# Two attention stages of a long kernel: SyncE's queue in another order, and a band set by GpSimd's selection in place of matmuls

## The chip, the cores and the metric

The kernel runs on one core of one Trainium2 chip. The metric is the device time of one launch in microseconds (us). The engines of the core work side by side, each through its own list of instructions: TensorE (matmuls into PSUM), VectorE, ScalarE, GpSimd, and SyncE, which here only issues DMA transfers. They wait for each other by semaphores.

## What is computed

The program is a chain of eight layers on `x` (32 x 64 tokens of 256 channels). The change touches the two that attend over channels, layer 0 and layer 4 ("stage 0" and "stage 4" of the kernel). Cut to these:

```python
def _L0_xattn_ref(q, k, v, gamma):        # q = layernorm(x), k = v = ctx; 8 heads over S = 64 positions
    qk = jnp.einsum('bhdq,bhdl->bhql', qh, kh) * scale      # 256 x 256 channels for each head
    ret = jnp.einsum('bhql,bhdl->bhdq', softmax(qk), vh)
    return gamma * ret.reshape(B, Dv, Lq)

def _L2_xattn_ref(mask, encodings, w_in, b_in, w_out, b_out, w_ct, b_ct, local_size):   # stage 4
    q, k, v = jnp.split(x @ w_in.T + b_in, 3, axis=-1)
    scores = jnp.einsum('bqhd,bkhd->bhqk', q, k) / jnp.sqrt(d)
    band = jnp.abs(idx[:, None] - idx[None, :]) <= local_size                # local_size = 64
    scores = jnp.where(band[None, None], scores, neg)
    o = jnp.einsum('bhqk,bkhd->bqhd', softmax(scores), v) @ w_out.T + b_out
    y = relu(o) * encodings
    return jnp.einsum('nit,io->not', y, w_ct) + b_ct
```

## The kernel before

All stages run one after the other; each engine has a method per stage. Stage 0 and stage 4 are both `ChannelAttention`. The tokens are cut into `NT` = 16 tiles of 128 rows. A tile holds 16 pairs of batch and head (8 rows each), and each pair has a 256 x 256 matrix of scores.

For accuracy, queries and keys are each split into three bf16 parts. GpSimd's `split` makes the parts (four instructions for a side), SyncE's `store_and_stack` writes them to DRAM (line 500) and reads them back six times for each side, rearranged into the rows of `q_stack` and `k_stack` (line 507, twelve reads of 64 KB per tile: "stack reads"). There are `N_STACK` = 4 stacks. A matmul of a slice of one stack with the other gives scores.

Each score is computed twice. The first products (`score_products`, line 263) go to VectorE, which takes the negated row maxima (line 345). When all 16 of a tile are there, VectorE splits them in three, TensorE transposes them (line 313), VectorE copies the result to `nmaxt` (line 370), and SyncE's `bounce_maxima` writes it to DRAM (line 514) and reads it back into three further rows of the tile's `q_stack` (line 517). The second products (`turned_products`, line 282) use these rows too, so they give the transposed scores with the maximum already subtracted. ScalarE takes their exponentials (line 415) into one of six `probs` buffers, and TensorE multiplies them with the values and with ones (`weighted_values`, line 301).

In stage 4 only a band of 64 channels on each side counts. `width` is 192 instead of 256, and each half of a product is followed by a second matmul that adds the band (0 or -3e38) from a bf16 tile with the identity as weights: line 266 for the first products, line 285 for the second. A weight outside the band is then exp of a very negative number, zero.

All engines go through the same steps `g` (`STEPS`), eight for each tile (`PER_TILE`). Step g = 8t + n has the first products of tile t, pairs 2n and 2n + 1. The second products of a tile come `LAG` = 12 steps after its first ones, and the weighted values 15 steps after. TensorE's order inside a step is fixed: first products, weighted values, turned products, then small work from a table that `background` makes. In that table the splitting of tile t begins 12 steps before its first products, and SyncE's `store_and_stack` for it stands 11 steps before them in stage 0 and 9 in stage 4. The maxima of tile t are turned and sent off in step 8t + 8, four steps ahead of the turned products that need them. In stage 4 the same table places four small products and their follow-up on ScalarE, VectorE and GpSimd.

## Time and profile before

| | |
|---|---|
| runs of the kernel before | 3008.18, 3014.43, 3014.64 us; median 3014.43 |
| the profiled execution | 3008.38 us, of which the span of the profile is 3006.6 |
| busy, share of the span | TensorE matmuls 88%, VectorE 66%, ScalarE 50%, GpSimd 34% |
| stage 0 | 0 to about 340 us |
| stage 4 | 2050 to about 2474 us |

A busy share is a mean over stages whose limits differ. The times below are microseconds from the start of the span. A row of the timeline has the start, the time it took, the engine (PE is TensorE, DVE VectorE, ACT ScalarE, POOL GpSimd, SPq SyncE's queue), the line, the instruction with its output and inputs, and how many in a row; in brackets, how long the engine was idle before and what ended the wait.

### The profile page before, as it was taken

To read this page: it belongs to the slowest core of one execution; us is meant where nothing else is said; L and a number is where in the kernel's file an instruction comes from. 1 tells how busy PE (TensorE), PEld (TensorE's weight loads), DVE (VectorE), ACT (ScalarE), POOL (GpSimd) and SP (SyncE) were. 2 spreads that over 40 slices of the span, in tenths; PEclk is the share of its full clock that TensorE was granted. 3 is DMA by queue.
4 is the path that set the end of the run, shared out by engine and by line. 5 is a ranking of instruction groups with operands and counts; after the bars stand their busy time and mean duration, and the time that the engine had idled before them with its cause. 6 is when DMAs were issued, how large, how long until landed. Compare 5 with 4: busy or idle time off the path is not lost.

```text
span 3006.6 us, 52391 instructions
## 1 busy us (share of the span) xinstructions
PE 2638.4 (88%) x19660; PEld 1604.9 (53%) x19774; DVE 1980.4 (66%) x4370; ACT 1515.6 (50%) x2989; POOL 1028.2 (34%) x1094
## 2 busy tenths in 40 slices
PE   4999897589999999869999999795899974689999
PEld 1555455345555555536666666563676752354556
DVE  7888414799999999765656565456455659754221
ACT  2555312289999999736666666311233335421110
POOL 6220000578888888713323232104111103200000
PEclk9999998899999999979999999796899996789999
DMA  5432000055556655430000000102322310020000
GB/s 124 75 73 52 33 1 20 5 98 115 113 115 117 117 116 110 85 137 1 1 1 1 1 1 1 41 1 47 59 53 55 61 55 4 1 82 1 7 7 15
DMA packets 376540, 150.30 MB, mean 50 GB/s; under 512 B 282688, under 2 KB 370880, under 8 KB 375296
## 3 DMA queue, kind: packets, MB, share of 16 engines
q1 hardware_dynamic: 376288, 146.95, 22.9%
q8 instruction: 156, 2.56, 0.4%
q14 instruction: 96, 0.79, 0.1%
HBM read 58.03 MB, written 15.47 MB: 24 GB/s over the span
## 4 chain that ended last, share of the span: by engine, by line
PE 54%; DVE 24%; DMA 7%; ACT 6%; POOL 3%; issue 3%; SPq 2%; another core or an unknown queue 1%; POOLq 0%; DVEq 0%; ACTq 0%
DVE l_mx L1511 12%; PE psum L990 11%; PE psum L1766 7%; PE psum L1011 7%; ACT l_probs_i L1575 5%; PE psum L301 4%; PE psum L1809 4%; PE psum L1758 4%; PE psum L282 2%; PE psum L1799 2%; PE psum L263 2%; SPq L507 2%; DMA l_max_dram<-l_nmaxt 2%; DVE l_nmax L345 2%; PE psum L1779 1%
## 5 line engine op out<-in xcount | busy, mean ns | idle before, releaser
L1511 DVE TENSOR_REDUCE l_mx<-psum 128x1 f32<-128x512 f32 x1024 | 630.7, 676 | 18.9 <-remote 17.9
L1575 ACT ACTIVATE l_probs_i<-psum,l_mx,l_sq 128x1024 uint8<-128x1024 f32 x512 | 611.5, 1200 | 22.4 <-PE psum L1407 21.4
L1665 POOL CAST l_probs_t<-l_probs_x 128x2048 bf16<-128x2048 uint8 x256 | 484.1, 1892 | 40.9 <-DMA l_probs_x<-l_probs_i 27.2
L415 ACT ACTIVATE l_probs<-psum 128x512 f32<-128x512 f32 (+1 forms) x512 | 250.9, 541 | 374.5 <-PE psum L285 216.6
L345 DVE TENSOR_REDUCE l_nmax<-psum 128x2 f32<-128x512 f32 (+1 forms) x512 | 294.0, 614 | 135.0 <-PE psum L266 107.6
L1420 PEld LDWEIGHTS psum<-l_v_nat,l_probs_t 128*128 128x128 bf16 x4096 | 241.2, 97 | 185.6 <-POOL l_probs_t L1665 10.6
L990 PE MATMUL psum<-l_yT,l_up 128*128 128x512 f32 (+2 forms) x640 | 288.3, 598 | 1.1 <-issue 1.1
L1910 ACT ACTIVATE l_swapped<-psum,l_cols 64x512 f32<-64x512 f32 x256 | 174.9, 683 | 207.5 <-PE psum L1766 204.3
L1420 PE MATMUL psum<-l_v_nat,l_probs_t 128*128 128x16 bf16 x4096 | 245.0, 170 | 7.3 <-POOL l_probs_t L1665 6.8
L1852 DVE SCALAR_TENSOR_TENSOR l_by_cos<-psum,l_cols,l_rope 128x512 f32<-128x512 f32 x128 | 96.1, 751 | 226.2 <-ACT l_swapped L1910 183.0
L263 PE MATMUL psum<-l_k_stack,l_q_stack 96*128 96x256 bf16 (+1 forms) x1024 | 192.8, 273 | 19.2 <-DMA l_k_stack<-l_parts_dram 12.8
L1407 PE MATMUL psum<-l_stack0k,l_stack0q 128*128 128x512 bf16 x512 | 195.8, 382 | 11.1 <-ACT l_probs_i L1575 4.1
L282 PE MATMUL psum<-l_q_stack,l_k_stack 99*128 99x256 bf16 (+1 forms) x1024 | 178.9, 265 | 28.9 <-DMA l_q_stack<-l_max_dram 23.3
L1407 PE MATMUL psum<-l_stack1k,l_stack1q 128*128 128x512 bf16 x511 | 194.6, 381 | 10.3 <-ACT l_probs_i L1575 3.5
L990 PEld LDWEIGHTS psum<-l_yT,l_up 128*128 128x128 f32 (+2 forms) x640 | 119.3, 188 | 151.6 <-issue 145.9
L1399 PE MATMUL psum<-l_stack0k,l_stack0q 128*128 128x512 bf16 x458 | 178.2, 390 | 22.5 <-DMA l_stack0k<-l_kT 14.1
L1970 POOL TENSOR_TENSOR l_q<-l_by_cos,l_swapped 128x512 f32<-128x512 f32 x64 | 81.3, 1270 | 326.3 <-DVE l_swapped L1854 326.3
L1399 PE MATMUL psum<-l_stack1k,l_stack1q 128*128 128x512 bf16 x456 | 177.0, 388 | 6.7 <-DVE l_mx L1511 5.5
L282 PEld LDWEIGHTS psum<-l_q_stack,l_k_stack 99*128 99x128 bf16 x1024 | 90.8, 99 | 123.9 <-issue 77.1
L301 PE MATMUL psum<-l_probs,l_vtm 128*32 128x256 f32 (+1 forms) x2048 | 150.4, 365 | 0.0
L1011 PE MATMUL psum<-l_down,l_hT 128*128 128x256 f32 (+2 forms) x640 | 145.1, 384 | 0.0
L301 PE MATMUL psum<-l_probs,l_ones_m 128*32 128x256 f32 (+1 forms) x2048 | 144.3, 353 | 0.0
(346 smaller groups left out, 4791.3 us busy)
## 6 DMA issues: line engine op xcount, KB each, us to landing
l_q_stack<-l_parts_dram SPq DMA_DIRECT2D x192, 64.0 KB
l_k_stack<-l_parts_dram SPq DMA_DIRECT2D x192, 64.0 KB
l_probs_x<-l_probs_i SPq DMA_TRANSPOSE x256, 2.8
l_parts_dram<-l_parts0q SPq DMA_DIRECT2D x16, 192.0 KB, 2.0
l_parts_dram<-l_parts0k SPq DMA_DIRECT2D x16, 192.0 KB, 4.4
l_parts_dram<-l_parts1q SPq DMA_DIRECT2D x16, 192.0 KB, 2.0
l_parts_dram<-l_parts1k SPq DMA_DIRECT2D x16, 192.0 KB, 4.6
x_res<-x SPq DMA_DIRECT2D x4, 512.0 KB, 5.8
```

Of the source, the lines that this page charges most:

```text
L263: m = e.matmul(o, q_stack[0:MAX_ROW, j, h * P:(h + 1) * P], k_stack[0:MAX_ROW, j, l0:l0 + w], start=True, stop=self.band is None)
L282: m = e.matmul(o, k_stack[0:MAX_ROW + 3, j, h * P:(h + 1) * P], q_stack[0:MAX_ROW + 3, j, l0:l0 + w], start=True, stop=self.band is None)
L301: m = e.matmul(out[32 * g:32 * g + 32, what * D + l0:what * D + l0 + w], lhs, pr[:, g % 2, h * w:(h + 1) * w], start=quad == 0 and h == 0 ...
L345: e.tensor_reduce(self.nmax[i][:, 2 * j:2 * j + 2], self.kit.bank(u % 2)[:, 0:2 * self.width].rearrange("p (h l) -> p h l", h=2), AX.X, AL ...
L990: m = e.matmul(o, self.ups[w][:, ch, i * P:i * P + r], self.yT[:, ch, b * BANK:(b + 1) * BANK], start=ch == 0, stop=ch == DC - 1)
L1011: m = e.matmul(self.kit.bank(6 + t % 2)[:, 0:D], self.hT[b % 2][0:self.rows[k], k, i * P:(i + 1) * P], self.down_w[0:self.rows[k], k, :], ...
L1399: e.matmul(self.kit.bank(u % MAX_RING), self.stacks[h % 2][0][0:KR, t * P:(t + 1) * P], self.stacks[h % 2][1][0:KR, b * BANK:(b + 1) * BAN ...
L1407: m = e.matmul(self.kit.bank(3 + 2 * (u % 2) + b % 2), self.stacks[h % 2][0][0:KR, t * P:(t + 1) * P], self.stacks[h % 2][1][0:KR, b * BAN ...
L1420: m = e.matmul(self.kit.bank(7)[:, t * HD:(t + 1) * HD], self.probs_t[n % RING][:, j, :], self.v_nat[:, j, h * HD:(h + 1) * HD], start=j = ...
L1511: e.tensor_reduce(self.mx[:, n % 4, b:b + 1], self.kit.bank(u % MAX_RING), AX.X, ALU.max).then_inc(s.maximum, 1)
L1575: e.activation(self.probs_i[n % RING][:, half * HALF:(half + 1) * HALF], self.kit.bank(3 + 2 * (u % 2), 2), ACT.Exp, bias=self.mx[:, n % 4 ...
L1665: e.tensor_copy(self.probs_t[n % RING].rearrange("p (c two) n -> p c two n", two=2), pairs).then_inc(s.whole, 1)
```

## The change

Two edits. In SyncE's queue, `store_and_stack` is taken apart: `store` writes both sides' parts without waiting for either to land, and `stack` does the twelve reads. For tiles 0 and 1 the reads still follow their writes; for tile t + 2 they now stand between the write of tile t's maxima and its read-back (`maxima_out`, `stack`, `maxima_in`). This holds for both stages. In stage 4, the turned products lose their band matmuls (the first products keep theirs), and GpSimd's new `mask` sets the weights outside the band to zero with two `affine_select` instructions for each buffer of `probs`; the weighted values wait for `masked` instead of `weights`.

```diff
@@ turned_products
                 m = e.matmul(o, k_stack[0:MAX_ROW + 3, j, h * P:(h + 1) * P], q_stack[0:MAX_ROW + 3, j, l0:l0 + w],
-                             start=True, stop=self.band is None)
-                if self.band is not None:
-                    m = e.matmul(o, self.kit.ident_b, self.band[:, h, l0:l0 + w], start=False, stop=True)
+                             start=True, stop=True)
             m.then_inc(s.turned_scores, 1)
@@ weighted_values
         if h == 0:
-            e.wait_ge(s.weights, NH8 * t + 4 * quad + 4)
+            if self.band is None:
+                e.wait_ge(s.weights, NH8 * t + 4 * quad + 4)
+            else:
+                e.wait_ge(s.masked, PER_TILE * t + 2 * quad + 2)
@@ gpsimd
+    def mask(self, e, t, n):
+        s, m = self.s, PER_TILE * t + n
+        pr = self.probs[m % 6].rearrange("p a (h l) -> p a h l", h=2)
+        low, high = pr[:, :, :, 0:P], pr[:, :, :, BAND:BAND + P]
+        e.wait_ge(s.weights, 2 * m + 2)
+        e.affine_select(low, low, [[0, 2], [-BAND, 2], [1, P]], ALU.is_ge, 0.0, base=BAND, channel_multiplier=-1
+                        ).then_inc(s.lows, 1)
+        e.wait_ge(s.lows, m + 1)
+        e.affine_select(high, high, [[0, 2], [BAND, 2], [-1, P]], ALU.is_ge, 0.0, base=0, channel_multiplier=1
+                        ).then_inc(s.masked, 1)
...
         for g in STEPS:
+            if self.band is not None and g >= LAG:
+                t, n = divmod(g - LAG, PER_TILE)
+                if t < NT:
+                    self.mask(e, t, n)
             for kind, t, phase in self.table[g]:
@@ sync
-    def store_and_stack(self, e, t):
+    def store(self, e, t):
+        s = self.s
+        for side in range(2):
+            e.wait_ge(s.split, 8 * t + 4 * (side + 1))
+            e.dma_start(self.parts_dram[side, t].rearrange("a p d -> p a d"), self.parts[t % 2][side]
+                        ).then_inc(self.out_sems(t % 2)[side], DMA)
+
+    def stack(self, e, t):
         s, i = self.s, t % N_STACK
         for side in range(2):
-            out = self.out_sems(t % 2)[side]
-            e.wait_ge(s.split, 8 * t + 4 * (side + 1))
-            e.dma_start(self.parts_dram[side, t].rearrange("a p d -> p a d"), self.parts[t % 2][side]).then_inc(out, DMA)
-            e.wait_ge(out, DMA * (t // 2 + 1))
+            e.wait_ge(self.out_sems(t % 2)[side], DMA * (t // 2 + 1))
...
                 if kind == "load" and phase == self.store_phase:
-                    self.store_and_stack(e, t)
+                    self.store(e, t)
+                    if t < 2:
+                        self.stack(e, t)
                 elif kind == "maxima" and phase == 1:
-                    self.bounce_maxima(e, t)
+                    self.maxima_out(e, t)
+                    if t + 2 < NT:
+                        self.stack(e, t + 2)
+                    self.maxima_in(e, t)
```

What it makes of SyncE's queue, for one tile in the steady part of either stage. Before (`l_parts_dram<-l_parts` is a part's write, `l_q_stack<-l_parts_dram` and `l_k_stack<-l_parts_dram` are stack reads, the last two rows are the maxima of the tile two before):

```order
L500 DMA l_parts_dram<-l_parts1q 128x3x256
L507 DMA l_q_stack<-l_parts_dram 8x16x256 x6
L500 DMA l_parts_dram<-l_parts1k 128x3x256
L507 DMA l_k_stack<-l_parts_dram 8x16x256 x6
L514 DMA l_max_dram<-l_nmaxt 32x3x128
L517 DMA l_q_stack<-l_max_dram 3x4096
```

The same piece of SyncE's queue after the change:

```order
L517 DMA l_parts_dram<-l_parts1q 128x3x256
L517 DMA l_parts_dram<-l_parts1k 128x3x256
L535 DMA l_max_dram<-l_nmaxt 32x3x128
L529 DMA l_q_stack<-l_parts_dram 8x16x256 x6
L529 DMA l_k_stack<-l_parts_dram 8x16x256 x6
L540 DMA l_q_stack<-l_max_dram 3x4096
```

The maxima's write has moved ahead of all twelve stack reads, and its read-back (line 540) now stands behind all twelve, where it had none directly ahead of it.

GpSimd in stage 4, from the first turned product of a tile on: the splitting of queries and of keys two tiles ahead. Before:

```order
L457 CAST l_parts0q<-l_qk 128x256
L459 TENSOR_TENSOR l_split_tmp<-l_qk,l_parts0q 128x256
L461 CAST l_parts0q<-l_split_tmp 128x256
L463 TENSOR_TENSOR l_parts0q<-l_split_tmp,l_parts0q 128x256
L457 CAST l_parts0k<-l_qk 128x256
L459 TENSOR_TENSOR l_split_tmp<-l_qk,l_parts0k 128x256
L461 CAST l_parts0k<-l_split_tmp 128x256
L463 TENSOR_TENSOR l_parts0k<-l_split_tmp,l_parts0k 128x256
```

The same place after the change, from the tile's first buffer of weights on:

```order
L473 AFFINE_SELECT l_probs<-l_probs 128x4x128
L476 AFFINE_SELECT l_probs<-l_probs 128x4x128
L458 CAST l_parts0q<-l_qk 128x256
L460 TENSOR_TENSOR l_split_tmp<-l_qk,l_parts0q 128x256
L462 CAST l_parts0q<-l_split_tmp 128x256
L464 TENSOR_TENSOR l_parts0q<-l_split_tmp,l_parts0q 128x256
L473 AFFINE_SELECT l_probs<-l_probs 128x4x128
L476 AFFINE_SELECT l_probs<-l_probs 128x4x128
L458 CAST l_parts0k<-l_qk 128x256
L460 TENSOR_TENSOR l_split_tmp<-l_qk,l_parts0k 128x256
L462 CAST l_parts0k<-l_split_tmp 128x256
L464 TENSOR_TENSOR l_parts0k<-l_split_tmp,l_parts0k 128x256
```

A pair of selections, each on 4 x 128 elements of every partition, now stands ahead of each side's splitting, and six more pairs follow until the next tile.

## Rows read from the trace of the kernel before

**Rows 1.** The page: the profiled span.

```profile
span 3006.6 us, 52391 instructions
```

**Rows 2.** Timeline of stage 0, one tile: SyncE's queue, TensorE, VectorE's copy.

```profile
170.96 0.31 SPq L514 DMA_DIRECT2D l_max_dram<-l_nmaxt  x1
172.41 0.24 SPq L517 DMA_DIRECT2D l_q_stack<-l_max_dram  x1
...
178.29 0.61 PE L282 MATMUL psum<-l_q_stack,l_k_stack 99*128 99x256 bf16 x4
...
187.36 0.34 DVE L370 COPY l_nmaxt<-psum 32x384 bf16<-32x384 bf16 x1
```

**Rows 3.** Timeline and chain (second row) of stage 4, one tile.

```profile
2229.54 0.26 PE L282 MATMUL psum<-l_q_stack,l_k_stack 99*128 99x192 bf16 x1 [0.46 <-DMA l_q_stack<-l_max_dram]
...
2230.15 0.76 ACT l_probs L415 x2
...
2242.38 0.34 DVE L370 COPY l_nmaxt<-psum 32x384 bf16<-32x384 bf16 x1 [0.94 <-PE psum L313]
...
2251.44 0.26 PE L282 MATMUL psum<-l_q_stack,l_k_stack 99*128 99x192 bf16 x1 [0.31 <-DMA l_q_stack<-l_max_dram]
...
2251.62 0.25 PE L282 MATMUL psum<-l_q_stack,l_k_stack 99*128 99x192 bf16 x1
```

**Rows 4.** Timeline of SyncE's queue in stage 4, the same tile.

```profile
2234.03 0.38 SPq L500 DMA_DIRECT2D l_parts_dram<-l_parts0q  x1
2236.02 2.10 SPq L507 DMA_DIRECT2D l_q_stack<-l_parts_dram  x6
2238.16 0.38 SPq L500 DMA_DIRECT2D l_parts_dram<-l_parts0k  x1
2242.56 2.10 SPq L507 DMA_DIRECT2D l_k_stack<-l_parts_dram  x6
2244.70 0.31 SPq L514 DMA_DIRECT2D l_max_dram<-l_nmaxt  x1
2249.34 0.24 SPq L517 DMA_DIRECT2D l_q_stack<-l_max_dram  x1
```

**Rows 5.** Two stretches: busy by engine, PE clock, DMA share, GB/s (last three).

```profile
2243.00:2243.50 0.50, 0.50 (x14) 0.39 (x16) 0.50 (x2) 0.00 (x0) 0.00 (x0) 1.00 0.04 10
2248.00:2248.50 0.50, 0.50 (x14) 0.20 (x7) 0.34 (x1) 0.00 (x0) 0.00 (x0) 1.00 0.03 3
```

**Rows 6.** Timeline: maxima's first copy and read-back, and tile 14's copy, both stages.

```profile
46.73 0.34 DVE L370 COPY l_nmaxt<-psum 32x384 bf16<-32x384 bf16 x1
...
57.11 0.25 SPq L517 DMA_DIRECT2D l_q_stack<-l_max_dram  x1
...
289.51 0.35 DVE L370 COPY l_nmaxt<-psum 32x384 bf16<-32x384 bf16 x1 [0.43 <-PE psum L313]
...
2103.57 0.35 DVE L370 COPY l_nmaxt<-psum 32x384 bf16<-32x384 bf16 x1 [0.16 <-PE psum L313]
...
2114.59 0.24 SPq L517 DMA_DIRECT2D l_q_stack<-l_max_dram  x1
...
2421.47 0.34 DVE L370 COPY l_nmaxt<-psum 32x384 bf16<-32x384 bf16 x1 [1.16 <-PE psum L313]
```

**Rows 7.** GpSimd's groups: line, operation, shapes, count; busy us, mean ns; idle.

```profile
L1665 POOL CAST l_probs_t<-l_probs_x 128x2048 bf16<-128x2048 uint8 x256 | 484.1, 1892 | 40.9 <-DMA l_probs_x<-l_probs_i 27.2
L1970 POOL TENSOR_TENSOR l_k<-l_by_cos,l_swapped 128x512 f32<-128x512 f32 x64 | 81.4, 1271 | 95.5 <-DVE l_swapped L1854 95.5
...
L463 POOL TENSOR_TENSOR l_parts0k<-l_split_tmp,l_parts0k 128x256 bf16<-128x256 f32 x16 | 10.8, 672 | 1.3
...
L461 POOL CAST l_parts0q<-l_split_tmp 128x256 bf16<-128x256 f32 x16 | 6.4, 398 | 1.0
```

**Rows 8.** Timeline of stage 4: a wait of TensorE, and the copy that follows.

```profile
2320.86 0.34 PE L282 MATMUL psum<-l_q_stack,l_k_stack 99*128 99x192 bf16 x1 [3.43 <-DMA l_q_stack<-l_max_dram]
...
2336.22 0.34 DVE L370 COPY l_nmaxt<-psum 32x384 bf16<-32x384 bf16 x1 [0.94 <-PE psum L313]
```

More of the change, by code:

```diff
@@ L211, in __init__ @@
         self.first = [0, D - self.width]
-        self.s = kit.semaphores(tag, "steps roots pool_set k_set q_set ones_set split out0q out0k out1q out1k in0 in1 in2 in3 "
+        self.s = kit.semaphores(tag, "steps roots pool_set k_set q_set ones_set masked lows split out0q out0k out1q out1k in0 in1 in2 in3 "
                             "max_out0 max_out1 max_in0 max_in1 max_in2 max_in3 scores maximum max_split side "
@@ L509, in store_and_stack, with maxima_out, maxima_in @@
                             ).then_inc(self.stack_sem(t), DMA)
-    def bounce_maxima(self, e, t):
-        s = self.s
-        e.wait_ge(s.side_read, self.use["maxima", t, 1] + 1)
+    def maxima_out(self, e, t):
+        e.wait_ge(self.s.side_read, self.use["maxima", t, 1] + 1)
         e.dma_start(self.max_dram[t].rearrange("a (r q) -> r a q", q=P), self.nmax_t[t % 2]
                     ).then_inc(self.max_out_sem(t), DMA)
+    def maxima_in(self, e, t):
         e.wait_ge(self.max_out_sem(t), DMA * (t // 2 + 1))
```

## Prediction, made before the changed kernel ran

> **What bounds the kernel now.** I read the page first: the span [rows 1], the busy shares, the share of each line in the chain. It shows only that several stages with different limits follow each other. The change touches the two attention stages, 0 to about 340 us and 2050 to about 2474 us, so from there I read the chain of waits, the timeline of SyncE's queue, and the timelines of TensorE and VectorE for one tile.
>
> In both stages one loop returns once per tile. VectorE copies the tile's maxima out of PSUM (call the end of that copy *ready*); SyncE writes them to DRAM and reads them back; then TensorE can do the tile's first turned product (call it *turn*). TensorE reaches that place in its order four steps after the transposes of the maxima, so it has fixed work between ready and turn, and other fixed work between turn and the next tile's ready.
>
> Stage 0: ready at 170.93, turn at 178.29, next ready at 187.36 + 0.34 = 187.70 [rows 2]. So 7.4 us from ready to turn and 9.4 from turn to ready. The maxima's write was issued at 170.96 and the read-back at 172.41: it landed 1.45 us after issue, and TensorE came for it five us later. TensorE's own order is the bound here.
>
> Stage 4: turn at 2229.54, ready at 2242.38 + 0.34 = 2242.72, turn at 2251.44 after 0.31 us idle that ended with the read-back [rows 3]. That is 13.2 and 8.7 us. Here SyncE is in the loop: its queue was held until 2244.70 by the stack reads and the wait for the k part's write, then the maxima's write took 4.64 us and the read-back 2.10 [rows 4]. TensorE was nearly done anyway (0.31 us idle), so this stage has two bounds within half a microsecond.
>
> **The price that decides: what a stack read leaves in the DMA queue.** [rows 4] show two transfers each in two surroundings. The q part's write, with nothing ahead of it, took from 2234.03 to 2236.02, 1.99 us; the k part's write of the same size, issued right behind six stack reads, took from 2238.16 to 2242.56, 4.40. The maxima's write took 1.45 us in stage 0 with an empty queue [rows 2], and 4.64 us from 2244.70 behind six stack reads [rows 4]. So what is issued behind stack reads lands when they are through. How long six take: issued from 2242.56; in the half microsecond from 2243.00 the DMA share is 0.04, and in that from 2248.00 it is 0.03 [rows 5], so the work ran from about 2243.45 to 2247.95: 0.9 us after the first issue it begins, and 4.5 us long. The write behind them landed 1.4 us after their end. SyncE issues six in 2.10 us, twice as fast as they are carried out.
>
> **The change, part by part.**
>
> *SyncE's queue.* Before, the maxima's write stood behind six stack reads and its read-back behind none. After (order of SyncE above), the write stands behind none, and its read-back behind all twelve. In words of the loop: ready, 0.35 for the issue of the write, 0.9 until the first stack read begins, 2 x 4.5 = 9.0 for twelve, 1.4 until the read-back behind them has landed: 11.7 us from ready to turn. The wait for the write itself (1.45) and the issue of twelve (2 x 2.1 + gaps = 4.3) lie inside. The parts' writes have landed by then in both stages: they are issued three steps earlier in stage 0, and in stage 4 (below) just before ready.
>
> The Trainium skill (DMA: Bandwidth & Descriptors, section on why a DMA increments its semaphore by 16) says that a transfer is spread over the largest number of engines up to 16 that divides the outermost dimensions, starting from the lowest-numbered. By it a stack read (8 partitions) uses eight engines and the read-back (3 rows) three of those same eight, so it would queue behind all twelve: the same 11.7 us, and a reason against the rival named first below. No row of this trace shows a read-back behind stack reads.
>
> Stage 0 by the sum: from the first turn, 57.11 + 2.1 = 59.2, to the ready of tile 14, 289.51 + 0.34 = 289.85, are 230.6 us [rows 6]; with fourteen times 9.4 from turn to ready, the thirteen others average 7.6. After: 14 x 9.4 + 13 x 11.7 = 283.7. The beginning gains: the k part's stack reads now follow the q part's directly, where before they were 6.5 us apart (2236.02 and 2242.56), so the pair is carried out about 2 us earlier; first ready 46.73 + 0.34 - 2 = 45.1, first turn 56.8 instead of 59.2. Together 56.8 + 283.7 = 340.5 against 289.85: **+51 us**. Tiles 14 and 15 have no stack behind them and keep their times.
>
> *TensorE.* 4 of 8 matmuls go from each group of turned products. With the band two of the remaining ones start 0.18 us apart with one L285 between them (2251.44 and 2251.62) [rows 3], so a group loses 4 x 0.09 = 0.34 us. Five groups stand between turn and ready: 13.2 - 1.7 = 11.5 us. That is worth nothing between ready and turn, where TensorE will wait anyway.
>
> *GpSimd.* Sixteen selects per tile of 128x512 f32, beside eight instructions of splitting (2 x (0.67 + 0.67 + 0.40 + 0.40) and gaps of 0.06: 4.8 us) [rows 7]. The trace has no select. Bounds: as a cast with one input, 0.40 for 256 elements and 1.89 for 2048, so 0.61 for 512; as an operation with two inputs on 512 elements, 1.27 [rows 7]. I take 0.9, in the middle: one input like the cast, but a count and a comparison for each element. With a gap of 0.07 a pair is 1.94, a tile 8 x 1.94 + 4.8 = 20.3 us, below the loop's 11.5 + 11.7 = 23.2. Between turn and ready the weighted values need the second pair: the two exponentials end 1.3 after turn (2230.15 + 0.76 - 2229.54 [rows 3]), pair, split, pair: 1.3 + 1.9 + 2.4 + 1.9 = 7.5, when TensorE comes at about 7.6. The k part is split at 9.9, before ready at 11.5. So masks cost nothing on the loop up to 1.08 us per select (8 x 2.3 + 4.8 = 23.2). The Trainium skill (GPSIMD Engine Reference, section 3.1) gives 1.8 cycles per element, 769 ns for 512, for a tight loop; by it a tile is 18.2 us and the loop stays as it is.
>
> Stage 4 by the sum: first turn 2114.59 + 2.1 = 2116.7, ready of tile 14 2421.47 + 0.34 = 2421.8, 305.1 us [rows 6]. After: 14 x 11.5 + 13 x 11.7 = 313.1; first turn at 2103.9 - 2 + 11.7 = 2113.6. Ready of tile 14 at 2426.7: **+5 us**. Behind it 19 groups are shorter by 0.34, 6.5 us at most, but some 20 pairs of selects at 1.94 take 39 us of the 40 left, so I count 0.
>
> *TensorE's clock.* At 2320.86 a group began after 3.43 us idle at 0.34 us per matmul, where others take 0.26 [rows 8, 3]: half clock, 1.2 GHz; the next ready came 15.7 us after that turn, not 13.2. So 2.5 us each time. After the change each of 14 waits in stage 0 is 11.7 - 7.4 = 4.3 us; I take half of them, 17 us, between none and all, 35, since one row cannot say how often. In stage 4 the masks break the wait in two; I take 4 of 14, 10 us. **+27 us**.
>
> Sum 51 + 5 + 27 = 83. The profiled execution took 3008.4, so 3091; the median of three is 3014.4, 6 above it, which would be 3097. I forecast 3094.
>
> **Rivals.**
> - *The read-back isn't held by the stack reads* (it uses DMA engines that they don't). For it: these rows show only writes held, no read-back. Against it: both writes were held to the end of the reads ahead. Then ready to turn is 0.35 + 4.3 + 2.1 = 6.8 us, below 7.4, and stage 0 gains only its start, 7 us (45.1 + 6.8 for 59.2). Stage 4 starts 8 earlier, and its period of 22.5 (13.2 and (305.1 - 14 x 13.2) / 13 = 9.3) falls to GpSimd's 20.3, 13.5 times 2.2 = 30. 3014 - 45 = 2969, faster. Stage 4 gains nothing more once a select takes over 1.03 us (8 x 2.2 + 4.8 = 22.4). 0.13.
> - *GpSimd becomes stage 4's bound.* A select at 1.27: pair 2.68, tile 26.2, 3.0 over the loop, 13.5 times = 41, and 20 pairs behind it 15 more: 3150. For it: a strided pattern of four rows of 128. 0.15.
> - *Twelve reads take less than twice six.* Say 6.5 us: ready to turn 9.2, stage 0 +18 (13 x (9.2 - 7.6), less the start), stage 4 about -28 (14 x 11.5 + 13 x 9.2 = 281 for 305, and its start): near 3005. Against it: six were already issued faster than carried out. 0.10, split over faster, same and slower.
> - The forecast, with its clock term between 0 and 70: 3067 to 3137. 0.62.
>
> A measurement of this kernel tells 0.2%, 6 us, from no change. Faster: 0.13 + 0.03; same: 0.04; slower: 0.62 + 0.15 + 0.03. The range from 3035 (twelve reads in 8 us and no clock term) to 3160 (selects at 1.3) leaves out most of the 0.13 and the ends.
>
> **What would show it.** Right: in stage 0 TensorE waits about 4 us per tile for the read-back, SyncE's read-back is issued about 4.6 us after ready and turn comes 11.7 after it; copies of maxima about 21 us apart in stage 0 (17 before) and 23 in stage 4; stretches at half clock in stage 0. Wrong: turn 7.4 after ready in stage 0 (first rival), TensorE's waits in stage 4 ending with selects and periods over 24 us (second), turn about 9 after ready (third).

## Result, and the profile after

The changed kernel takes 3140.59 us (median of 4 runs, 3138.07 to 3149.72) where the kernel before takes 3014.07 beside it: ratio 1.043, 95% interval 1.0405 to 1.0455, 126 us slower. The forecast was 3094, the range 3035 to 3160.

The page of the profiled execution; the first row answers to [rows 1]. The second is the group of turned products: busy time, mean ns, idle before, and what ended it.

```profile
span 3139.6 us, 51630 instructions
...
L282 PE MATMUL psum<-l_q_stack,l_k_stack 99*128 99x256 bf16 (+1 forms) x1024 | 159.9, 285 | 134.9 <-DMA l_q_stack<-l_max_dram 109.0
```

TensorE stood idle for 134.9 us ahead of this group, always at the first product of a tile; 109 us of it are put down to the maxima's read-back.

The timeline of stage 0, one tile, SyncE, TensorE and VectorE's copy: it answers to [rows 2].

```profile
188.35 0.35 DVE L371 COPY l_nmaxt<-psum 32x384 bf16<-32x384 bf16 x1 [0.43 <-PE psum L314]
...
188.72 0.32 SPq L535 DMA_DIRECT2D l_max_dram<-l_nmaxt  x1
189.14 2.12 SPq L529 DMA_DIRECT2D l_q_stack<-l_parts_dram  x6
191.35 2.10 SPq L529 DMA_DIRECT2D l_k_stack<-l_parts_dram  x6
193.50 0.30 SPq L540 DMA_DIRECT2D l_q_stack<-l_max_dram  x1
...
199.63 1.04 PE L282 MATMUL psum<-l_q_stack,l_k_stack 99*128 99x256 bf16 x4 [3.44 <-DMA l_q_stack<-l_max_dram]
...
206.56 0.61 PE L282 MATMUL psum<-l_q_stack,l_k_stack 99*128 99x256 bf16 x4
...
211.45 0.35 DVE L371 COPY l_nmaxt<-psum 32x384 bf16<-32x384 bf16 x1 [0.43 <-PE psum L314]
```

Ready is at 188.70 and the read-back is issued 4.8 us later, behind twelve stack reads. The turn comes at 199.63, 10.9 us after ready (7.4 before); in the other tiles with stack reads ahead of the read-back it is 11.0 to 13.3. From the turn to the next ready (211.80) pass 12.2 us, where [rows 2] have 9.4. The first group of four products takes 1.04 us, a later one 0.61.

The same for one tile of stage 4; it answers to [rows 3, 4].

```profile
2346.46 0.35 DVE L371 COPY l_nmaxt<-psum 32x384 bf16<-32x384 bf16 x1 [0.24 <-PE psum L314]
...
2346.84 0.32 SPq L535 DMA_DIRECT2D l_max_dram<-l_nmaxt  x1
...
2351.62 0.37 SPq L540 DMA_DIRECT2D l_q_stack<-l_max_dram  x1
...
2359.62 0.82 PE L282 MATMUL psum<-l_q_stack,l_k_stack 99*128 99x192 bf16 x4 [5.44 <-DMA l_q_stack<-l_max_dram]
...
2373.49 0.34 DVE L371 COPY l_nmaxt<-psum 32x384 bf16<-32x384 bf16 x1 [0.24 <-PE psum L314]
```

Ready to turn is 12.8 us here (8.7 in [rows 3]), turn to ready 14.2 (13.2).

What the longer second part is, stretches of these tiles and of both stages show: stretch, its length, busy time of PE, PEld, DVE, ACT and POOL, the granted clock, DMA share and GB/s. The answers to [rows 5] are the first of these.

```profile
193.50:199.60 6.10, 2.70 (x40) 1.26 (x30) 2.47 (x5) 1.09 (x2) 0.00 (x0) 0.92 0.70 136
199.60:206.40 6.80, 6.77 (x50) 3.52 (x50) 2.96 (x8) 2.17 (x4) 4.28 (x8) 0.57 0.02 5
206.40:211.40 5.00, 5.00 (x63) 2.77 (x57) 3.55 (x10) 2.55 (x5) 0.00 (x0) 1.00 0.00 2
...
100.00:380.00 280.00, 222.31 (x2302) 116.59 (x2298) 163.48 (x337) 101.29 (x187) 38.46 (x72) 0.85 0.29 50
2217.00:2550.00 333.00, 264.94 (x3095) 181.52 (x3095) 168.41 (x430) 105.45 (x242) 185.33 (x308) 0.88 0.28 48
```

While TensorE waits for the read-back the DMA engines are busy with the stack reads (share 0.70). Right behind the wait the granted clock is 0.57: TensorE does most of its next 6.8 us at 1.2 GHz, though it is busy all the time. This returns in every tile of stage 0 from the second to the fourteenth and in the first fourteen of stage 4, so over the two stretches of the last rows the granted clock is 0.85 and 0.88.

GpSimd's groups in stage 4, which answer to [rows 7]:

```profile
L473 POOL TENSOR_SCALAR_AFFINE_SELECT l_probs<-l_probs 128x512 f32<-128x512 f32 x128 | 82.1, 642 | 155.8 <-ACT l_probs L416 155.6
L476 POOL TENSOR_SCALAR_AFFINE_SELECT l_probs<-l_probs 128x512 f32<-128x512 f32 x128 | 82.1, 641 | 8.8
```

A select takes 0.64 us, just above the prediction's lower bound of 0.61.

The time by stage, from the same two executions: stage 0 ends 89.4 us later (339.79 before, 429.19 after); stage 4 takes 39.2 us more (from its first instruction to the work that follows it 451.1 before, 490.3 after); the rest is 4.4. These two executions are 133 us apart, the medians 126. The copies of the maxima follow each other at 23.8 us in stage 0 (17.0) and at 25.6 in stage 4 (22.5), means over thirteen periods.

### The profile page after: what moved, and what is told of

It reads as the page before. It is cut to its first block, busy times and chain, and to the rows that moved or that the text cites. A ratio compares the mean times of both kernels' runs of the same rounds, so it can differ in the third digit from the quotient of the medians.

```text
span 3139.6 us, 51630 instructions
## 1 busy us (share of the span) xinstructions
PE 2655.2 (85%) x19148; PEld 1590.8 (51%) x19262; DVE 1978.2 (63%) x4370; ACT 1515.6 (48%) x2989; POOL 1190.7 (38%) x1350
## 4 chain that ended last, share of the span: by engine, by line
PE 55%; DVE 22%; DMA 6%; ACT 6%; SPq 4%; issue 3%; POOL 3%; another core or an unknown queue 1%; POOLq 0%; DVEq 0%; ACTq 0%
DVE l_mx L1541 11%; PE psum L1020 10%; PE psum L1796 7%; PE psum L1041 6%; PE psum L302 5%; DMA l_q_stack<-l_max_dram 5%; ACT l_probs_i L1605 5%; PE psum L1839 3%; PE psum L1788 3%; PE psum L282 3%; SPq L529 3%; PE psum L263 2%; PE psum L1829 2%; DVE l_y L117 1%; PE psum L1809 1%
## 5 line engine op out<-in xcount | busy, mean ns | idle before, releaser
L1605 ACT ACTIVATE l_probs_i<-psum,l_mx,l_sq 128x1024 uint8<-128x1024 f32 x512 | 611.6, 1200 | 20.8 <-PE psum L1437 19.5
L282 PE MATMUL psum<-l_q_stack,l_k_stack 99*128 99x256 bf16 (+1 forms) x1024 | 159.9, 285 | 134.9 <-DMA l_q_stack<-l_max_dram 109.0
L263 PE MATMUL psum<-l_k_stack,l_q_stack 96*128 96x256 bf16 (+1 forms) x1024 | 206.2, 289 | 15.8 <-DMA l_k_stack<-l_parts_dram 9.9
L282 PEld LDWEIGHTS psum<-l_q_stack,l_k_stack 99*128 99x128 bf16 x1024 | 82.5, 104 | 240.8 <-issue 104.6
L1429 PE MATMUL psum<-l_stack0k,l_stack0q 128*128 128x512 bf16 x458 | 178.0, 389 | 24.0 <-DMA l_stack0k<-l_kT 14.2
L302 PE MATMUL psum<-l_probs,l_vtm 128*32 128x256 f32 (+1 forms) x2048 | 160.8, 388 | 8.5 <-POOL l_probs L476 8.5
L302 PE MATMUL psum<-l_probs,l_ones_m 128*32 128x256 f32 (+1 forms) x2048 | 153.3, 373 | 0.0
```

The source lines that it names most:

```text
L263: m = e.matmul(o, q_stack[0:MAX_ROW, j, h * P:(h + 1) * P], k_stack[0:MAX_ROW, j, l0:l0 + w], start=True, stop=self.band is None)
L282: m = e.matmul(o, k_stack[0:MAX_ROW + 3, j, h * P:(h + 1) * P], q_stack[0:MAX_ROW + 3, j, l0:l0 + w], start=True, stop=True)
L302: m = e.matmul(out[32 * g:32 * g + 32, what * D + l0:what * D + l0 + w], lhs, pr[:, g % 2, h * w:(h + 1) * w], start=quad == 0 and h == 0 ...
L1429: e.matmul(self.kit.bank(u % MAX_RING), self.stacks[h % 2][0][0:KR, t * P:(t + 1) * P], self.stacks[h % 2][1][0:KR, b * BANK:(b + 1) * BAN ...
L1605: e.activation(self.probs_i[n % RING][:, half * HALF:(half + 1) * HALF], self.kit.bank(3 + 2 * (u % 2), 2), ACT.Exp, bias=self.mx[:, n % 4 ...
```

## The experiments

Each ratio is to the kernel before, run on the same chip. The periods are those of the maxima's copies in the profiled execution, a mean over thirteen tiles, from the second copy to the fifteenth. The kernel before had medians from 2999.88 to 3010.66 us beside these runs, so the ratios compare better with each other than the times.

| kernel | ratio (95% interval) | stage 0, us a tile | stage 4, us a tile |
|---|---|---|---|
| before | 1 | 17.0 | 22.5 |
| changed | 1.0430 (1.0405 to 1.0455) | 23.8 | 25.6 |
| queue_only | 1.0422 (1.0383 to 1.0460) | 22.9 | 25.8 |
| mask_only | 1.0005 (0.9992 to 1.0019) | 17.0 | 22.2 |
| readback_first | 0.9844 (0.9828 to 0.9859) | 16.9 | 19.4 |
| six_behind | 0.9867 (0.9850 to 0.9885) | 17.3 | 19.7 |
| nine_ahead | 1.0149 (1.0109 to 1.0189) | 21.3 | 21.9 |
| other_queue | 0.9839 (0.9824 to 0.9853) | 17.3 | 19.6 |
| filler | 1.0240 (1.0220 to 1.0260) | 21.1 | 23.6 |
| first_with_band | 0.9903 (0.9888 to 0.9918) | 17.0 | 21.2 |
| no_selects | 0.9785 (0.9756 to 0.9814) | 17.0 | 18.4 |
| no_band | 0.9837 (0.9812 to 0.9862) | 17.0 | 19.7 |
| selects_late | 0.9817 (0.9799 to 0.9834) | 16.9 | 18.7 |
| no_band_late | 0.9771 (0.9752 to 0.9790) | 17.1 | 18.2 |

**The two halves of the change, apart.** *queue_only* is the kernel before with the changed functions of SyncE:

```diff
-    def store_and_stack(self, e, t):
-    def bounce_maxima(self, e, t):
+    def store(self, e, t):
+    def stack(self, e, t):
+    def maxima_out(self, e, t):
+    def maxima_in(self, e, t):
     def sync(self, e):
```

> The rearranged SyncE queue alone; stage 4 keeps its band matmuls and has no selects. Theory 1 (the queue is the whole loss): stage 0 ends as in the changed kernel (about 429 us after the start, 89 later than before), and stage 4, where each turned group again carries its four band matmuls of together 0.34 us, is slower than in the changed kernel by 1.5 to 2.5 us per tile: 3160 to 3180 us in all. Theory 2 (the selects or their waits take a good part of stage 4's 39 us): stage 4 is no slower than in the changed kernel and the whole is 3110 to 3140 us.

3130.96 us, ratio 1.0422: the queue alone makes the whole loss. The time is in the second theory's range. That stage 4 would be still slower than in the changed kernel was wrong (490.7 us against 490.3), though each group carries 0.34 us more. TensorE's waits in stage 4 say why: line, what it waited for, us in total, times, longest.

```profile
PE psum L282 <- DMA l_q_stack<-l_max_dram: 36.9, 11, 6.3
PE psum L282 <- issue: 10.1, 3, 4.1
```

In the changed kernel the same two are 54.8 and 11.7, together 19.5 us more. Two things are in that. The matmuls taken away between ready and turn became waiting, since the read-back is the bound there. And ready to turn itself is 0.7 us shorter in this execution, 11.5 us for 12.2 in the mean of fourteen tiles, some 9 us in all. That is not the selects' doing: stage 0 has the same instructions in both kernels, and there it is 0.8 us shorter too (11.3 for 12.2), and the work behind stage 0 began 13 us earlier. A single profile of these stages is no surer than that, and the two ratios, 1.0422 and 1.0430, are the same within their intervals. Whether the second half of the change gains some 9 us here or nothing is therefore open.

*mask_only* is the other half, on the kernel before with its SyncE:

```diff
-                             start=True, stop=self.band is None)
-                if self.band is not None:
-                    m = e.matmul(o, self.kit.ident_b, self.band[:, h, l0:l0 + w], start=False, stop=True)
+                             start=True, stop=True)
...
+    def mask(self, e, t, n):
```

> SyncE's queue as before; the band's matmuls are left out of the turned products and GpSimd's selects stand in their place, as in the changed kernel. Theory 1: stage 0 does not move (its end at 340 us), stage 4 gains 20 to 40 us, since TensorE loses 0.34 us per turned group and the 0.64 us selects end below the following group: 2975 to 2995 us. Theory 2 (GpSimd becomes the bound): stage 4 gains nothing or loses, 3010 us or more.

3000.64 us, ratio 1.0005: no gain, and in neither theory's range. GpSimd isn't stage 4's bound here: it is busy for 182 us of the 287 from 2125 to 2412. The timeline of one tile of stage 4, SyncE's queue and the turn:

```profile
2259.04 2.36 SPq L525 DMA_DIRECT2D l_k_stack<-l_parts_dram  x6
2261.44 0.31 SPq L532 DMA_DIRECT2D l_max_dram<-l_nmaxt  x1
2264.78 0.25 SPq L535 DMA_DIRECT2D l_q_stack<-l_max_dram  x1
...
2267.15 0.50 PE L282 MATMUL psum<-l_q_stack,l_k_stack 99*128 99x192 bf16 x4 [1.78 <-DMA l_q_stack<-l_max_dram]
```

It is the old chain of [rows 4]: the maxima's write behind six stack reads. TensorE now waits 1.78 us for it where [rows 3] have 0.31.

**Where the read-back stands.** *readback_first* moves one line of the changed kernel:

```diff
                     self.maxima_out(e, t)
+                    self.maxima_in(e, t)
                     if t + 2 < NT:
                         self.stack(e, t + 2)
-                    self.maxima_in(e, t)
```

> The changed kernel with one line moved: the maxima's read-back is issued ahead of the twelve stack reads of tile t+2. Theory 1 (the stack reads ahead of the read-back are the loss): from the maxima's copy to the turned products it takes 4 to 5 us instead of 12, TensorE no longer waits for the read-back, the clock stays at its full level for nearly all of both stages, and the kernel takes 2940 to 2970 us, less than before. Theory 2 (the reads, now behind the read-back, come too late for the score products of tile t+2, or their traffic slows the read-back all the same): 3000 us or more.

2954.79 us, ratio 0.9844: all of the loss is gone and the kernel is faster than before. One tile of stage 4:

```profile
2250.35 0.34 DVE L371 COPY l_nmaxt<-psum 32x384 bf16<-32x384 bf16 x1
...
2252.17 0.27 SPq L540 DMA_DIRECT2D l_q_stack<-l_max_dram  x1
...
2252.55 2.86 SPq L529 DMA_DIRECT2D l_q_stack<-l_parts_dram  x6
```

The read-back is issued 1.5 us after ready, TensorE comes to the turn after its own work without waiting, and the granted clock is 1.00 from 2113 to 2350 us. Eleven periods in a row are 19.69 to 19.70 us, and TensorE never waits for a transfer at the turn: the order of the engines' own work is the bound.

*six_behind* leaves the six q-stack reads ahead of the read-back, *nine_ahead* nine:

```diff
                     if t + 2 < NT:
-                        self.stack(e, t + 2)
+                        self.stack(e, t + 2, (0,))
+                        self.stack(e, t + 2, (1,), range(0, 3))
                     self.maxima_in(e, t)
+                    if t + 2 < NT:
+                        self.stack(e, t + 2, (1,), range(3, 6))
```

`stack` here takes the sides (0 is q, 1 is k) and which of a side's six reads. The diff is that of nine_ahead; six_behind has all of side 1 behind the read-back.

> The changed kernel with the six k-stack reads of tile t+2 moved behind the read-back; the six q-stack reads stay ahead of it. If what is ahead of the read-back is paid at 0.75 us per stack read (twelve reads 9 us), six reads make it 0.35 + 0.9 + 4.5 + 1.4 = 7.2 us from the end of the maxima's copy to the landing, and TensorE comes to the turned products 7.2 to 7.4 us after that copy anyway: no wait, no fallen clock, the time of the kernel with the read-back first (2955 us, 0.984 of before) within 8 us. If the loss is not proportional (the read-back suffers as soon as any stack read is ahead of it): 3020 us or more.

> The changed kernel with three of the k-stack reads behind the read-back, nine reads ahead of it. At 0.75 us a read the read-back lands 9.4 us after the maxima's copy, TensorE waits some 2 us in each of 28 tiles. Theory 1 (only the wait counts): 2955 + 28 x 2 = about 3010 us. Theory 2 (a wait of 2 us also lets the clock fall in most tiles, at some 2.5 us each): 3050 to 3090 us.

2967.42 us (0.9867) and 3053.64 us (1.0149). With six the turn comes 7.2 to 8.1 us after ready in stage 4, and TensorE waits 0.8 us at most behind the first tile; the time is 4 us above the range that was expected, but by the ratios the kernel is only 7 us behind readback_first, inside the 8 expected. With nine it is in the second theory's range. The timeline of nine_ahead, stage 0:

```profile
175.86 0.34 DVE L371 COPY l_nmaxt<-psum 32x384 bf16<-32x384 bf16 x1 [0.43 <-PE psum L314]
...
179.91 0.30 SPq L541 DMA_DIRECT2D l_q_stack<-l_max_dram  x1
...
186.76 0.61 PE L282 MATMUL psum<-l_q_stack,l_k_stack 99*128 99x256 bf16 x4 [3.06 <-DMA l_q_stack<-l_max_dram]
```

10.6 us from ready to turn. Ratios 0.984, 0.987, 1.015, 1.043 for none, six, nine and twelve reads ahead: free up to the 7.4 us of work that TensorE has anyway, then 0.028, 85 us, for each three. Three reads are by estimate 0.75 x 3 = 2.25 us of wait, in 28 tiles 63 us; the rest goes with the granted clock, with nine ahead 0.90 in stage 0 and 0.95 in stage 4.

*other_queue* lets ScalarE issue the read-back on its own queue. SyncE still issues all twelve stack reads right behind the maxima's write.

```diff
     def scalar(self, e):
...
             for kind, t, phase in self.table[g]:
-                if kind == "load":
+                if kind == "maxima" and phase == 1:
+                    self.maxima_in(e, t)
+                elif kind == "load":
                     self.load_scalar(e, t, phase)
...
     def sync(self, e):
...
                         self.stack(e, t + 2)
-                    self.maxima_in(e, t)
```

> The changed kernel with the read-back issued by ScalarE on its own queue, as soon as the maxima's write has landed, while SyncE still issues the twelve stack reads ahead of nothing. Theory 1 (the read-back is held by the place in SyncE's queue: by the 4 to 5 us of issuing and by the reads that stand ahead of it in the same queue): it lands 3 to 5 us after the maxima's copy, TensorE doesn't wait, 2950 to 2980 us. Theory 2 (the DMA engines are busy with the stack reads and share their time, whatever the queue): it lands 7 us or later, 3020 us or more.

2961.20 us, ratio 0.9839, as good as issuing it first, and in the first theory's range. The first tile shows it without TensorE's own work in the way:

```profile
47.40 2.11 SPq L531 DMA_DIRECT2D l_q_stack<-l_parts_dram  x6
...
48.44 0.50 ACTq L542 DMA_DIRECT2D l_q_stack<-l_max_dram  x1
...
49.61 3.09 SPq L531 DMA_DIRECT2D l_k_stack<-l_parts_dram  x6
...
52.03 1.01 PE L282 MATMUL psum<-l_q_stack,l_k_stack 99*128 99x256 bf16 x4 [0.43 <-DMA l_q_stack<-l_max_dram]
```

And the same tile of the changed kernel:

```profile
51.82 0.30 SPq L540 DMA_DIRECT2D l_q_stack<-l_max_dram  x1
...
58.99 1.01 PE L282 MATMUL psum<-l_q_stack,l_k_stack 99*128 99x256 bf16 x4 [7.32 <-DMA l_q_stack<-l_max_dram]
```

TensorE has the read-back 3.6 us after its issue here, and 7.2 us after it in the changed kernel. But that doesn't show yet that the queue does it. ScalarE issued the read-back at 48.44, when three of the twelve reads had been issued; in the changed kernel all twelve had. Tile 11 of the same stage of other_queue, where ScalarE came to it late, tells more:

```profile
233.89 2.11 SPq L531 DMA_DIRECT2D l_q_stack<-l_parts_dram  x6
...
236.10 2.10 SPq L531 DMA_DIRECT2D l_k_stack<-l_parts_dram  x6
...
236.58 0.24 ACTq L542 DMA_DIRECT2D l_q_stack<-l_max_dram  x1
...
242.94 0.61 PE L282 MATMUL psum<-l_q_stack,l_k_stack 99*128 99x256 bf16 x4 [1.55 <-DMA l_q_stack<-l_max_dram]
```

Eight reads had been issued, and TensorE waited until 6.4 us after the issue. By the prediction's own terms, a read-back behind k reads is there 0.35 + 0.9 + 0.75 x k + 1.4 us after ready: 4.9 for three and 8.7 for eight. Measured are 5.1 in the first tile, 9.5 in this one and 8.2 in tile 9, also behind eight. So on a queue of its own the read-back still comes about when the reads issued ahead of it are through. What this run gains is mostly the early issue; its first theory had the time right and its reason, the place in SyncE's queue, is not shown apart from it. No run issues the read-back on another queue behind all twelve, which would settle the rest. The Trainium skill (DMA: Bandwidth & Descriptors, "Queues, rings and completion order") says that SyncE and ScalarE each have a ring of their own on the same sixteen engines. The profile of other_queue agrees on the rings, for it lists the read-backs under q10 and SyncE's transfers under q1; and tile 11 fits engines that are shared.

**The clock by itself.** *filler* gives TensorE something to do while it waits:

```diff
+            if 1 <= t and t + 2 < NT:
+                e.wait_ge(s.weights, NH8 * t - 2)
+                for i in range(26):
+                    e.matmul(self.kit.bank(3 + NH8 * t % 3)[:, 0:D], self.kit.ident_b[0:MAX_ROW, :],
+                             q_stack[0:MAX_ROW, i % 8, :], start=True, stop=True)
             e.wait_ge(self.max_in_sem(t), DMA * (t // N_STACK + 1))
```

> The changed kernel, and ahead of the wait for the read-back (tiles 1 to 13 of both stages) TensorE runs 26 matmuls of 128x256 whose result is overwritten, at 0.11 us each at full clock some 2.8 us, into the bank that the next turned product writes. They add work and take none away. Theory 1 (half of the loss beyond the wait is the clock that falls in the wait): the clock stays full through most of both stages, each tile gets 1.5 to 3 us shorter, and the kernel takes 3060 to 3110 us. Theory 2 (the clock's share is small, the wait alone counts): within 10 us of 3140, or slower.

3073.83 us, ratio 1.0240, by the ratios 57 us less than the changed kernel although 676 matmuls are added. Stretches of both stages:

```profile
174.00:340.00 166.00, 156.16 (x1759) 91.61 (x1760) 110.70 (x222) 68.38 (x126) 21.33 (x40) 0.99 0.31 59
2250.00:2450.00 200.00, 182.25 (x2247) 129.21 (x2248) 121.73 (x288) 69.24 (x161) 120.18 (x202) 0.99 0.28 54
```

The granted clock is 0.99 in each; from the first ready to the fifteenth it is 0.98 and 0.97, where the changed kernel has 0.87 in both. It still fell in three tiles of stage 0, behind waits of 1.6 to 2.4 us, and in three of stage 4. In a tile where it didn't, turn to ready is again 9.4 us in stage 0 and 12.5 in stage 4. This is a test, not a remedy: the read-back first is 3.9% better. The two profiled executions are 63 us apart: 41 of them lie between turn and ready, the clock's share, and 22 between ready and turn, which is 0.8 us shorter. The second part needn't come from the added matmuls: queue_only, run on the same chip beside filler and without them, has the shorter stretch too: 11.3 us in stage 0, where filler has 11.4 and the changed kernel 12.2.

**What the selects cost.** *first_with_band* is readback_first with the band's four matmuls back in each turned group and no selects.

> The kernel with the read-back first, and the band's matmuls back in the turned products, no selects: the value of the second half of the change where TensorE doesn't wait. Theory 1: 8 groups of 0.34 us per tile in 15 to 16 tiles, part of it taken back by VectorE's maxima at the end of a tile: 20 to 40 us slower than 2955, 2975 to 2995 us. Theory 2 (the selects are worth nothing, as with the queue of before): within 8 us of 2955.

2980.80 us, ratio 0.9903, theory 1: with TensorE as the bound the second half of the change is worth 0.6%. Its steady period is 21.51 us against 19.70, 1.81 less with the selects; but 8 groups of 0.34 are 2.75. *no_selects* looks for the missing 0.95: readback_first without `mask`, and without the wait for it.

> The kernel with the read-back first, without GpSimd's selects (no band in the turned products and no select: the weights outside the band aren't set to zero, so this part of the computation is left out). Theory 1 (the selects are hidden): stage 4 has the same 19.7 us a tile, the whole within 6 us of the kernel with the selects. Theory 2 (they hold TensorE's weighted values or GpSimd's splits): 10 us or more faster.

2936.84 us, ratio 0.9785, steady period 18.75: the selects cost 0.95 us a tile, theory 2, though TensorE hardly waits for one. VectorE shows where. Of its five small operations that split a tile's maxima, the first two and the last in no_selects (the two between take 0.18 and 0.19 us):

```profile
2254.01 0.18 DVE L353 CAST l_nmaxp<-l_nmax 128x32 bf16<-128x32 f32 x1
2254.23 0.19 DVE L355 TENSOR_TENSOR l_max_tmp<-l_nmax,l_nmaxp 128x32 f32<-128x32 f32 x1
...
2254.90 0.18 DVE L361 CAST l_nmaxp<-l_max_tmp 128x32 bf16<-128x32 f32 x1
```

And in readback_first, with GpSimd's selects and TensorE's transposes of the split maxima:

```profile
2267.17 0.69 POOL L476 TENSOR_SCALAR_AFFINE_SELECT l_probs<-l_probs 128x512 f32<-128x512 f32 x1
2267.18 0.19 DVE L358 TENSOR_TENSOR l_max_tmp<-l_nmax,l_nmaxp 128x32 f32<-128x32 f32 x1
...
2267.40 0.50 DVE L360 CAST l_nmaxp<-l_max_tmp 128x32 bf16<-128x32 f32 x1
...
2267.82 0.63 POOL L473 TENSOR_SCALAR_AFFINE_SELECT l_probs<-l_probs 128x512 f32<-128x512 f32 x1
2267.94 0.56 DVE L362 TENSOR_TENSOR l_max_tmp<-l_max_tmp,l_nmaxp 128x32 f32<-128x32 f32 x1
...
2268.52 0.64 POOL L476 TENSOR_SCALAR_AFFINE_SELECT l_probs<-l_probs 128x512 f32<-128x512 f32 x1
2268.53 0.66 DVE L364 CAST l_nmaxp<-l_max_tmp 128x32 bf16<-128x32 f32 x1
...
2269.25 0.34 PE L314 MATMUL psum<-ident_b,l_nmaxp 128*32 128x128 bf16 x3 [0.58 <-DVE l_nmaxp L364]
```

An operation of 0.18 or 0.19 us that starts inside a select ends with that select: 2267.40 + 0.50 = 2267.90, the select 2267.86; 2267.94 + 0.56 = 2268.50 and 2268.45; 2268.53 + 0.66 = 2269.19 and 2269.16. The split takes 2.45 us from its first start to its last end instead of 1.07, TensorE waits 0.58 us for it, and the copy of the maxima, ready itself, comes later. (TensorE's own waits for selects come to 8.7 us in readback_first and 8.5 in the changed kernel, 6.3 of those in the last two tiles.) The reductions, which read PSUM, keep their time (542 and 546 ns). The Trainium skill (SBUF — State Buffer, "SBUF: two separate sides") has the rule: VectorE and GpSimd share a pair of SBUF ports under an exclusive lock, taken by VectorE in a two-port mode or with two SBUF inputs, and the later one stands still until the other is done. The rows agree, except that the two-input operation at 2267.18 passed, a hundredth behind the select's start; that select took 0.69 us instead of 0.64, and this returns in eleven tiles.

*selects_late* tests that cause by taking the overlap away:

```diff
+                    done = (g + 1) // PER_TILE
+                    if g % PER_TILE in (PER_TILE - 1, 0) and done <= NT:
+                        e.wait_ge(s.max_split, 5 * done)
                     self.mask(e, t, n)
```

> The kernel with the read-back first, and GpSimd holds back the selects of two groups per tile (the last of one tile's eight and the first of the next) until VectorE has split the tile's maxima: the five small operations of that split then run with no select beside them. Theory 1 (a select beside them lengthens VectorE's small SBUF operations, 0.18 to 0.19 us each alone against up to 0.66 us, and that is what the selects cost TensorE): the five take 1.1 us again instead of 2.5, stage 4 falls from 19.70 us a tile to 18.5 to 18.9, 12 to 18 us in all, 2935 to 2945 us (0.978 to 0.981 of before). Theory 2 (the selects cost TensorE time in another way, such as late weights or late splits on GpSimd): 19.6 us a tile or more, 2950 us or more.

2949.71 us, ratio 0.9817. The time is inside neither theory's range, the period is in the first's: stage 4's steady period fell from 19.70 to 18.88 us, and the transposes no longer wait. That is 11 us in 14 tiles, 0.4% of the kernel; the ratios differ by 0.3%, and the intervals touch (0.9828 and 0.9834), so the gain of the whole is less sure than that of the stage. Two of the five operations still meet a select and take 0.40 and 0.50 us.

*no_band* drops the band from the score products of readback_first too. A row's maximum is then over all its columns in the half; the selects keep the weights outside the band at zero.

> The kernel with the read-back first, and the band's matmuls taken out of the score products too: a row's maximum is then over all its 192 columns of a half instead of those of the band, which only shifts the exponent, and the selects still set the weights outside it to zero. TensorE loses four more matmuls of 0.085 us per group of four products, 8 groups a tile. Theory 1 (TensorE is still the bound): 1.5 to 2.7 us a tile, 20 to 40 us less, 2915 to 2935 us (0.971 to 0.977 of before). Theory 2 (VectorE's chain, whose maxima already hold TensorE at a tile's end, becomes the bound): less than 10 us gained.

2953.98 us, ratio 0.9837: nothing gained, theory 2. The four matmuls that went from each group became a wait for VectorE's split, 1.56 us in each of ten tiles:

```profile
2253.67 0.34 PE L312 MATMUL psum<-ident_b,l_nmaxp 128*32 128x128 bf16 x3 [1.56 <-DVE l_nmaxp L362]
```

*no_band_late* has both edits.

> The same waits on GpSimd in the kernel whose score products have no band either. Theory 1 (VectorE's split, lengthened by the selects, is why leaving out the band's score matmuls gained nothing): the 1.6 us wait per tile of the maxima's transposes falls below 0.5, 17.5 to 18.5 us a tile in stage 4, 2920 to 2935 us (0.972 to 0.977 of before). Theory 2: no better than the kernel that holds the selects back and keeps the band in the score products.

2937.89 us, ratio 0.9771, the best version found whose result is still computed in full: 2.3% below the kernel before. Its period is 18.2 us, the wait 0.71 and not under 0.5:

```profile
2244.57 0.34 PE L312 MATMUL psum<-ident_b,l_nmaxp 128*32 128x128 bf16 x3 [0.71 <-DVE l_nmaxp L362]
```

## Why the prediction was right, and where its sizes were off

**The read-back behind twelve reads: right.** Ready to turn was put at 11.7 us; it is 12.2 in the mean of fourteen tiles in both stages (11.3 and 11.5 in queue_only), and with nine reads about 10, with six 7.2 to 8.1. The ladder of six, nine and twelve and the move of the read-back itself bear out both the price of 0.75 us a read and the place where it begins to count. The first rival (the read-back is not held) and the third (twelve take less than twice six) fall with them. What other_queue adds is that the reads issued ahead of it count even when it stands in a queue of its own.

**Stage 0: +51 without the clock, measured about 62.** The prediction divided the period of before into 9.4 us, read from one tile, and 7.6, the remainder. Over all tiles of that trace turn to ready is 9.6 and ready to turn 7.4, so the wait grew by 4.8 us in thirteen tiles. The gain at the beginning did not come either: the first ready was put 2 us earlier and the first copy is at 46.68 us, against 46.73 in [rows 6].

**TensorE's four matmuls: right in size, and hardly a gain in this kernel.** Between groups with nothing else between them the turned products begin 1.90 us apart in readback_first and 2.25 before. Turn to ready at full clock and without selects is 11.4 us in no_selects, the 11.5 of the prediction.

**The selects: not hidden.** "So masks cost nothing on the loop up to 1.08 us per select" is the step that failed. Each select is even shorter than the 0.9 taken, GpSimd has time left, and its chain (pair, split, pair) was not the trouble in the loop: TensorE waited 2.2 us for selects there, in all fourteen tiles together. What was missing in the sum is that a select lengthens what VectorE does beside it: turn to ready at full clock is 12.5 (filler), not 11.5. Fourteen tiles make about 15 us. The second rival, GpSimd as stage 4's bound, had the wrong place for a true cost.

**The clock: under-sized.** 17 us were put on stage 0 for half of the waits, 10 on stage 4 for 4 of 14. The clock fell in every tile but the first of stage 0 and in all fourteen of stage 4. In the mean of fourteen tiles turn to ready is 11.6 us in stage 0, where it was 9.6 at full clock, together 27 us; in stage 4 it is 13.4, and 12.2 in readback_first at full clock, together 17. That makes 44, not 27. How often it falls was the wrong part: nearly every wait counts, at 2.0 and 1.2 us each, less than the 2.5 read from [rows 8]. The filler kernel, with 41 us less between turn and ready, bears out the size.

**Stage 4: +15 with its clock term, measured +39.** 5 were forecast without the clock, 15 are the selects, 17 the clock, 6 the 0.4 us by which ready to turn is longer than 11.7, and 2 to 3 the start and the end, which gained less than forecast. 6 go off again, since turn to ready without selects is 11.1 us in the mean of fourteen tiles (no_selects), and the prediction took 11.5, a steady tile's, for each.

Sum by these steps: 62 + 27 + 39 = 128, where the two profiled executions have 129 in these stages (the medians moved by 126). Of the 46 us beyond the forecast's 83, 17 belong to the clock, 15 to the selects, 11 to stage 0's wait and its missing start, and 3 to the rest of stage 4. The time came out inside the range for the reason that was given, with two terms too small in the same direction.

## What to carry to other kernels

A small transfer that an engine will wait for has to be issued ahead of the bulk ones, by whichever engine can issue it early. Count each transfer that is issued before it as its full duration, and compare the sum with the work that the waiting engine has left: up to there it is free, beyond it each one is paid, and TensorE pays a second time through its clock. Work moved to an engine with time to spare can lengthen what a third engine does beside it; look for small operations on the path that run at the same time. And instructions taken from an engine that waits are worth little until the wait is gone: here the same exchange of matmuls for selects gave nothing (mask_only, 1.0005), and with the read-back first 0.6%.

## What the hardware showed that was not expected

- VectorE's operations on SBUF of 0.18 us last until the end of a GpSimd select that runs when they start, up to 0.66 us, except the one that started 0.01 us behind a select's start; reductions that read PSUM keep their 0.54 us.
- TensorE at full load behind a wait of 3.4 us ran most of its next 6.8 us at half clock (0.57 granted). Dummy matmuls in the wait (26 of 96x256, 3.0 us together) brought the stages to 0.98 and 0.97. In one tile the clock stayed full with 3.2 us of idle left behind them, in three others it fell behind 1.6 to 2.4 us.
- A transfer of 24 KB issued by ScalarE while SyncE issued twelve of 64 KB took 3.6 us to the matmul that waited for it when three of the twelve had been issued, and 6.4 us when eight had; behind all twelve in SyncE's queue it took 7.2.
- A select with a pattern of four rows of 128 costs 0.64 us for 128x512 float32, close to the 0.61 that the prediction interpolated for a cast of that size.
